# Unread matmuls ahead of the first block, four gathers and one sum issued sooner, one halving moved

### Which function is being tuned?

```python
def reference(dense_ctx, ids, tbl_0, ..., tbl_31, W_top1, b_top1, W_top2, b_top2, W_top3, filter_0, filter_1):
    # 1024 samples, 32 tables (fields) of width 32, two layers of 128
    e = jnp.stack([tbl_0[ids[:, 0]], ..., tbl_31[ids[:, 31]]], axis=1)      # (1024, 32, 32)
    x0, prev, outs = e, e, []
    for W in (filter_0, filter_1):                   # (1, 32*32, 128) and (1, 32*128, 128)
        z = jnp.einsum('bhd,bmd->bhmd', x0, prev)
        b, h, m, d = z.shape
        cur = jax.nn.relu(jnp.einsum('bpd,pn->bnd', z.reshape(b, h * m, d), W[0]))
        prev = cur
        outs.append(cur)
    z = jnp.sum(jnp.concatenate(outs, axis=1), axis=-1)                     # (1024, 256)
    h = jnp.concatenate([z, dense_ctx], axis=1)
    h = jnp.maximum(h @ W_top1 + b_top1, 0.0)
    h = jnp.maximum(h @ W_top2 + b_top2, 0.0)
    return h @ W_top3
```

### Which lines change?

TensorE waits for a tile set by VectorE (`cur_h[:, 3]`, first written by the kernel itself some steps later) and for the first transposed columns, and then issues 42 products into bank 6 that nothing reads; it issues 10 more at the start of step 0, ahead of block 0's first group. GpSimd issues the four gathers of step -2 in that step, after a wait for the second low part of block 0's pairs, no longer in step -1. It sums block 0's first scaled column at place 7 of step 0 instead of place 12. VectorE halves the first two chains of block 0 at place 13 of step 1 instead of place 8.

```diff
+AHEAD, BETWEEN = 42, 10
...
                             pool.wait_ge(group_scaled, GROUPS * (DQ * k + d % DQ + 1))
                             if isinstance(k, int) and k == 0:
                                 pool.wait_ge(first_scaled, GROUPS // 2 * (d % DQ + 1))
-                        if has(i, inner, 0 if d >= 2 else -1):
+                        if has(i, inner, 0 if d >= 2 else -1) and not (not inner and (i, q) == (0, 12)):
                             sum_scaled(i if d >= 2 else i - 1, (d - 2) % DQ)
                         if has(i, inner, ahead):
                             fold_scaled(k, d % DQ)
+                    if not inner and (i, q) == (0, 7):
+                        sum_scaled(0, 0)
...
                         if POOL_AT["gather"][n] == q and fetch:
-                            if not inner and i == -2:
-                                continue
-                            if not inner and i == -1:
-                                gather(4 * group - 4 + n, parity)
+                            if not inner and i == -2 and n == 0:
+                                pool.wait_ge(pair_lo_ready[1], 1)
                             gather(4 * group + n, parity)
...
             dve.memset(last_hl[64:P].bitcast(F32), 0.0).then_inc(last_padded, 1)
+            dve.memset(cur_h[:, 3].bitcast(F32), 1.0).then_inc(still_made, 1)
...
-                    if q == DVE_AT["halve"][0]:
+                    if q == (13 if not inner and i == 1 else DVE_AT["halve"][0]):
                         halve_chains(i, inner, 0)
...
+            def unread(count):
+
+                still = cur_h[:, 3]
+                for _ in range(count):
+                    pe.matmul(bank[:, 6, :], still[:, 0, :], still, start=True, stop=True)
+
...
             def step(i, r, inner):
+                if not inner and i == 0:
+                    unread(BETWEEN)
...
+            pe.wait_ge(still_made, 1)
+            pe.wait_ge(columns_made, 1)
+            unread(AHEAD)
             run_steps(pe, step, 4, 4, BLOCKS - 4)
```

More of the change, by code:

```diff
@@ L144, in build_program @@
         w1_in, w2_in, ident_in = sem("w1_in"), sem("w2_in"), sem("ident_in")
-        last_padded, w1_summed, w1_hi, w1_ready = sem("last_padded"), sem("w1_summed"), sem("w1_hi"), sem("w1_ready")
+        still_made, last_padded, w1_summed, w1_hi, w1_ready = sem("still_made"), sem("last_padded"), sem("w1_summed"), sem("w1_hi"), sem("w1_ready")
         w2_hi, w2_lo = sem("w2_hi"), sem("w2_lo")
```

### What did one profiled run look like?

How to read it: one execution, slowest core, us unless ns; L and a number is a source line. 1 busy time by engine, 2 the same in 40 slices (tenths; PEclk the granted TensorE clock), 3 DMA queues, 4 the chain that set the end, 5 groups by cost and what they waited for, 6 DMA issues and landing times.

```text
span 1698.1 us, 30138 instructions
## 1 busy us (share of the span) xinstructions
PE 1620.8 (95%) x7104; PEld 1333.8 (79%) x7104; DVE 1518.4 (89%) x4736; ACT 1362.3 (80%) x4481; POOL 1332.1 (78%) x1071
## 2 busy tenths in 40 slices
PE   0589999999999999999999999999999999999999
PEld 0368888888888888888888888888888888888876
DVE  0679999999999999999999999999999998898897
ACT  1458888888888888888888888888888888888881
POOL 7778888888878887888888888789888876675651
PEclk9999999999999999999999999999999999999999
DMA  3567677776676677667767766776776667667440
GB/s 113 160 140 159 145 158 161 162 158 140 156 167 148 145 167 162 136 154 156 153 155 163 162 138 155 163 160 136 166 166 137 155 158 162 134 157 164 87 87 14
DMA packets 131681, 248.76 MB, mean 146 GB/s; under 512 B 24068, under 2 KB 52996, under 8 KB 131432
## 3 DMA queue, kind: packets, MB, share of 16 engines
q0 software_dynamic: 45056, 138.44, 44.7%
q1 hardware_dynamic: 85976, 108.83, 20.5%
q10 hardware_dynamic: 528, 0.39, 0.1%
HBM read 100.77 MB, written 12.59 MB: 67 GB/s over the span
## 4 chain that ended last, share of the span: by engine, by line
PE 94%; DVE 2%; POOL 2%; issue 1%; ACT 0%; DMA 0%; ACTq 0%; DVEq 0%
PE bank L812 31%; PE bank L813 31%; PE bank L814 31%; POOL rows L292 2%; PE bank L832 1%; DVE chain L708 1%; DVE halves L720 1%; DVE pair_z L644 0%; DVE w_l L608 0%; PE bank L927 0%; ACT work L493 0%; DVE out L728 0%; DMA rows<-tbl,ids_now 0%; DMA ids_all<-ids 0%; ACT pair_hi L458 0%
## 5 line engine op out<-in xcount | busy, mean ns | idle before, releaser
L493 ACT ACTIVATE work<-bank,x_rows 128x128 f32<-128x128 f32 x4064 | 1148.7, 391 | 243.0 <-PE bank L814 228.9
L708 DVE SCALAR_TENSOR_TENSOR chain<-bank,x_rows,chain 128x128 f32<-128x128 f32 x3072 | 846.5, 341 | 65.0 <-PE bank L814 56.6
L812 PE MATMUL bank<-w_h,cur_h 128*128 128x512 f32 x2048 | 799.7, 390 | 15.3 <-DVE chain L708 8.5
L813 PE MATMUL bank<-w_h,cur_l 128*128 128x512 f32 x2048 | 798.3, 390 | 0.0
L814 PE MATMUL bank<-w_l,cur_h 128*128 128x512 f32 x2048 | 798.1, 390 | 0.0
L812 PEld LDWEIGHTS bank<-w_h,cur_h 128*128 128x128 f32 x2048 | 385.0, 188 | 100.4 <-DVE chain L708 10.2
L814 PEld LDWEIGHTS bank<-w_l,cur_h 128*128 128x128 f32 x2048 | 385.2, 188 | 80.3
L813 PEld LDWEIGHTS bank<-w_h,cur_l 128*128 128x128 f32 x2048 | 385.1, 188 | 79.5
L360 POOL TENSOR_TENSOR scaled_sum<-work 128x512 f32<-128x512 f32 x256 | 340.4, 1330 | 69.9 <-ACT work L493 66.8
L304 POOL TENSOR_TENSOR pair_lo<-pair_z,pair_hi 128x1024 fp32r<-128x1024 f32 x124 | 315.8, 2547 | 72.7 <-DVE chain L708 72.3
L708 DVE SCALAR_TENSOR_TENSOR chain<-bank,x_rows,scaled_sum 128x128 f32<-128x128 f32 x1024 | 286.5, 341 | 49.4 <-PE bank L814 42.4
(11 more groups left out here) (89 smaller groups left out, 641.2 us busy)
## 6 DMA issues: line engine op xcount, KB each, us to landing
work<-work POOLq DMA_DIRECT2D x256, 512.0 KB, 5.0
rot<-turned SPq DMA_DIRECT2D x256, 256.0 KB, 5.1
base<-turned SPq DMA_DIRECT2D x63, 256.0 KB, 4.9
last_hl<-turned SPq DMA_DIRECT2D x128, 64.0 KB, 4.4
turned<-columns SPq DMA_DIRECT2D x248, 32.0 KB
rows<-tbl,ids_now POOLq DMA_INDIRECT x256
turned<-columns SPq DMA_DIRECT2D x256, 16.0 KB
work<-w SPq DMA_DIRECT2D x1, 2048.0 KB, 9.6
```

What stands on the lines that cost most here:

```text
L493: mul = act.activation(scaled[:, d, g, N * j:N * j + N], bank[:, U_SCALED[q], N * j:N * j + N], ACT.Copy, scale=x_rows[:, r % 8, f, d:d + 1])
L708: dve.scalar_tensor_tensor(chain[:, d, j, :], bank[:, U_CHAINED[GROUPS * d + g], N * j:N * j + N], x_rows[:, slot % 8, GROUP * (GROUPS + g ...
L812: pe.matmul(acc, wh, hi, start=start, stop=False)
L813: pe.matmul(acc, wl, hi, start=False, stop=False)
```

### How long did it take before?

| what | value |
|---|---|
| time, median of 3 runs | 1697.75 us (1697.4 to 1700.2) |
| the profiled execution's own time | 1699.94 us |
| its span in the profile | 1698.1 us |
| PE (TensorE) busy | 1620.8 us, 95% |
| DVE (VectorE) busy | 1518.4 us, 89% |
| ACT (ScalarE) busy | 1362.3 us, 80% |
| POOL (GpSimd) busy | 1332.1 us, 78% |
| granted TensorE clock, mean | 0.997 |
| first matmul begins | 57.83 us |

### Faster or slower?

New time over old: 0.9969, so close to no change.

The changed kernel takes 1693.2 us (median of 10 runs, 1692.49 to 1695.92), the kernel before 1699.16 us in the runs beside it: a ratio of 0.9969, 95% interval 0.996 to 0.9978. So it is faster, by 5 to 6 us (5.3 by the ratio, 5.96 between the medians) where 10 were forecast, and the time lies inside the stated range of 1684 to 1694. Beside later sets of runs the kernel before took 1698.43 and 1698.2 us, so a difference between sets is good to about 1 us.

The account below looks back on a forecast made before the run. TensorE bounds the steady state, so time is won only in the ramp before about 120 us; 1.7 + 1.7 + 7 = 10.4 us, less 0.5 us for block 0's later start, gave 1688 us, range 1684 to 1694.

Parts of the forecast that it names:

- The halving: Block 0's halving moved five groups later in step 1: takes 0.7 us or two or three; 6 to 8 us come back.
- the way to the slower side: Moved halving meets GpSimd's second low part, stalls as long; extra products overrun by 3 us: 1699 us; slower 0.02.
- The unread products: Before the pair products, 42 take 11 to 12 us; 10 before block 0's first group fit a 2.52 us wait.
- Gathers and sum: Block 0's first sum no longer follows folds and late gathers; VectorE's 3.53 us wait shrinks, worth 1.6 to 2 us.
- the clock's term: Ten extra products hold TensorE's clock up; the half clock at 70 to 80 us no longer costs 1.7 us.
- the 0.5 us: Start of block 0 on TensorE: it comes later, a loss of 0.5 us.

### Why was the prediction right in its direction and wrong in its size?

**The main cause of the measured outcome.** VectorE's first halving in step 1 took 7.36 us beside GpSimd's operations on SBUF. At its new place it takes 1.59 us, and with the other parts the kernel is 9.76 us ahead when step 2 begins. But the halving which the change leaves at place 8 of step 2 is now held up beside GpSimd's sum and second low part: it takes 4.24 us instead of 0.68, TensorE stands idle 3.32 us and then runs at half clock for a while, and the lead falls to 4.5 us. With that halving moved too the kernel took 1688.45 us, and with GpSimd's one low part of that moment cut to 8 columns, and no halving moved further, 1688.08 us: 4.75 and 5.1 us under the changed kernel's 1693.2 us (4.2 and 5.1 us by their ratios to the kernel before). That much was given back.

**What bounds the kernel.** The prediction said that TensorE bounds the steady state and that time is won only before about 120 us. The first half held: between 160 and 1600 us TensorE is busy throughout in both traces (1440.00 of 1440 us). The second didn't: the ramp doesn't end at 120 us, it ends where the engines last disturb one another, and the second stall lies at 129 to 134 us.

**The halving, the step that failed.** Its move was priced at 6 to 8 us, from the stall of 7.27 us and the gap and slow products behind it, and the moved halving itself at 0.7 us or two or three. That one instruction was priced well (1.59 us). What failed is the term for the kernel as a whole: with the halving put back alone the kernel took 1695.88 us, so in this kernel the move is worth 2.7 us, and alone in the kernel before it is worth 1.7 us (1696.52 beside 1698.2 us). The price of the first stall was right: from 1695.88 us, with that stall in full and no second one, to 1688.45 us, with both halvings moved, are 7.4 us. The sum lacked the second stall, which was put at nothing without a word. The prediction looked for a new stall only at the halving that was moved, against the same step's second low part, and called that the way to the slower side. It didn't ask of the halvings that stay.

Why the second halving is stalled only once the first is not can be read from the traces, and is argued rather than shown. With the first stall in place GpSimd is ahead of the others and waits for them, 5.41 us for ScalarE before the sum at 123.90 us and 0.96 us for VectorE before the first low part of step 2:

```profile
123.90 1.30 POOL L360 TENSOR_TENSOR scaled_sum<-work 128x512 f32<-128x512 f32 x1 [5.41 <-ACT work L493]
...
135.29 2.40 POOL L304 TENSOR_TENSOR pair_lo<-pair_z,pair_hi 128x1024 fp32r<-128x1024 f32 x1 [0.96 <-DVE chain L708]
```

In the changed kernel GpSimd waits at most 0.3 us at a time between 103 and 133 us. The difference that is left at the halving is small: in the two traces with the first stall it begins 1.26 us after the start of GpSimd's sum and takes 0.68 or 0.69 us; in the four traces without it that leave this halving and the low part as they are, it begins 0.94 or 0.95 us after and takes 4.23 to 4.25 us. So a shift of 0.3 us between two engines goes with 4 to 5 us of the kernel's time.

**The unread products.** Their 42 were said to take 11 to 12 us and to end when the pair products begin: 12.31 us, ended 57.7 us, pair products from 57.58 us. They were also said to bring back 1.7 us of half clock at 70 to 80 us. They brought nothing that can be measured: without any of them the kernel took 1693.17 us, with them 1693.2 us, where either can be off by about 1 us. Nor do they hold the clock up each time: of five traces with them three have no stretch at half clock from 60 to 90 us, one (with the halving put back) has it at 66 to 69 us and the changed kernel's own at 82 to 85 us. Two waits take up most of what they save. The pair products end at 60.7 us instead of 62.5, but GpSimd's low part then waits for the four gathers put in front of it (started at 63.66 us, before 63.73). And block 1's `cur` can come behind the copy of a base in ScalarE, whose transfer doesn't depend on TensorE: in the changed kernel's trace the chain of waits leads through it.

```profile
70.86 4.03 DMA base<-turned
74.89 0.52 DVE work L629 x2
75.41 2.20 issue
...
81.68 0.42 PE bank L815
```

That trace also shows the clock falling later, at 81.7 us (products 0.43 us apart to 85.1 us), behind the gaps that the late base had caused. None of the six variants' traces has a stretch at half clock between 80 and 90 us, so it marks that execution more than the kernel. In three traces of kernels equal to the changed one up to there, `cur` of block 1 starts at 75.93 or 75.94 us instead of 77.46, against 76.60 us without the unread products: those seem to be worth some 0.66 us at that point, of which the times show nothing.

**Gathers and sum.** They were said to be worth 1.6 to 2 us by VectorE's wait of 3.53 us for the first sum, less 0.5 us for a later start of block 0. The start was not later (64.99 for 65.04 us); the sum came at 81.08 us instead of 88.51, and VectorE's wait ahead of its first chain fell to 0.37 us, while that for the second sum grew from 0.60 to 1.43 us (2.69 us with the halving put back), so part of it only moved. All that the change has beside the halving measured 2.55 us (1698.43 less 1695.88 us), and since the unread products are worth nothing measurable in the changed kernel, these should carry it; neither was run alone. With the gathers late again the kernel took 1694.2 us beside 1693.2, so about 1 us of it, or nothing, hangs on them.

**The rest of the sum.** The terms were 1.7 us for the clock, 1.7 for the sum and 7 for the halving, less 0.5, together 9.9 us. With the second stall out of the way as well the kernel gained 9.98 us (1698.43 less 1688.45 us), which agrees with the sum, partly by luck: the clock's term was nothing that could be measured and the 0.5 us were not lost. The lead of 9.76 us at the start of step 2 agrees with it by luck alone, as that execution had lost time to the late base and the half clock at 77 to 85 us. Step 2 begins at 115.97 us in it, and at 113.47 and 113.22 us in the traces with the next halving moved and with the low part cut, whose kernels are equal to the changed one up to there: 12.3 and 12.5 us ahead of the trace of the kernel before, which is itself about 1 us longer than its median. The miss is the 4 to 5 us given back after that point.

### What carries over to other kernels?

When a change removes a stall, ask of every later instruction of the same kind what it meets at its new time: the old stall may have been what kept two engines clear of each other, and here the traces with and without it differ by only 0.3 us at that point. Compare the two traces at equal marks (the same instruction of the same block), not only at the end; here the lead goes 9.8 us, then 4.5 us, and the place where it falls points to the cause. Take more than one trace of a kernel where differences of 2 us matter: the one used here had a late transfer of its own. Keeping TensorE's clock up with unread products pays only where TensorE's own pace sets the next wait; look first for the transfer or the other engine's work that ends at the same time.

### What did the runs show of the hardware that I had not expected?

- VectorE's sum of two SBUF tiles (`halves<-chain`, 0.68 us alone) can outlast the one operation of GpSimd that it meets. In the kernel before and with the halving put back it began 0.1 us after a low part (2.45 us) and took 7.36 us, past a sum and a fold's issue and through the second low part. It doesn't need a pause of GpSimd: beside a sum that only a fold's issue and a gather follow it took 1.03 us (118.27 us in the changed kernel, the sum from 117.40 to 118.75 us). The Trainium skill, "SBUF — State Buffer", section "SBUF: two separate sides", says that VectorE (in a 2-port mode or with two SBUF inputs) and GpSimd share one port pair by an exclusive lock, for a whole instruction each. The traces agree that VectorE waits beside GpSimd; an estimate by that rule alone lets the wait end with one instruction of GpSimd, of which the longest here took 2.8 us, and the measured 7.36 us decide. Chain operations, which read PSUM and SBUF, kept their 0.26 us pace beside the same GpSimd work (12 in 3.18 us).
- Cutting one GpSimd operation by 2.1 us shortened the halving by 3.3 us. Between the sum's end and the start of the second low part lay 0.5 us in each stall (108.87 to 109.39 us, 129.86 to 130.39 us), less than the halving's own 0.68 us, which may be why it didn't get in between them. No run tests this, and the spans shown for GpSimd are rough.
- TensorE's clock at the lower level shows as products 0.43 us apart, against 0.23 us. It fell in the changed kernel behind the gap of 3.32 us, some six products after the restart and not at it; with the halving put back, behind 6.51 us, at once (0.79 us for the first product). The length of the gap doesn't settle it: behind 3.34 us in the kernel before with the halving moved, and behind 3.30 us with the gathers put back, it was low at once too (0.80 and 0.79 us). The Trainium skill, "TensorE: Matmul & The Clock Gate", section "What's actually happening", has the same two levels, the lower one for an idle engine.
- ScalarE began its copy of block 2's base 6.1 us after the transfer's issue in the changed kernel's trace (70.86 to 76.92 us), and 3.8 to 5.0 us after it in the six variants' traces; the copy began anywhere from 74.68 to 76.92 us in four traces of kernels that are equal up to there. Why it varies stays open.
